# A four-layer kernel: split scores in fp32r for the 32-head attention, and phase 2 with its two sequences out of step

### What is the reference?

```python
def _L2_xattn_ref(q, k, v, Wq, Wk, Wv, Wfc, bfc):        # q, k, v: (8, 128, 256)
    qh = (q @ Wq.T).reshape(N, S_, 32, 8).transpose(0, 2, 1, 3)
    kh = (k @ Wk.T).reshape(N, S_, 8, 8).transpose(0, 2, 1, 3)
    vh = (v @ Wv.T).reshape(N, S_, 8, 8).transpose(0, 2, 1, 3)
    kh = jnp.repeat(kh, 4, axis=1)
    vh = jnp.repeat(vh, 4, axis=1)
    score = jnp.einsum('bhqd,bhkd->bhqk', qh, kh) / math.sqrt(8)
    attn = jax.nn.softmax(score, axis=-1)
    out = jnp.einsum('bhqk,bhkd->bhqd', attn, vh)
    out = out.transpose(0, 2, 1, 3).reshape(N, S_, 256)
    return out @ Wfc.T + bfc

x = x + _L2_xattn_ref(_layernorm(x), ctx, ctx, ...)
x = x + _L2_ffn_ref(_layernorm(x), ...)      # 4-bit weights and a low-rank part, relu
x = x + _L3_xattn_ref(_layernorm(x), ctx, ...)   # a decaying scan over ctx, its mean, a layer norm
x = x + _L3_ffn_ref(_layernorm(x), ...)      # 16 experts, the best 2 of each row
```

### What does the change do?

Keys and queries of the attention are split into a part rounded to fp32r and the remainder, and the parts are stacked on the partitions, three blocks of 32 rows: the projections write each of them three times (`wkp2` and `wqp2` are padded accordingly, now two halves t of four key heads each). Rows 0 to 31 hold the rounded key and rounded query, rows 32 to 63 the rounded key and the remainder of the query, rows 64 to 95 the remainder of the key and the rounded query; rows 96 to 103 take the negated maxima, in two parts too. Each score product is one fp32r matmul with 512 columns. The two query halves are copied by ScalarE and the remainder is made by VectorE. The eight row maxima go to a small tile first and are spread and split after the last. The loop over turns is taken apart: `l2x` of one sequence is woven with `rest` of the other. Tiles for the split parts lie where the 4-bit weights were loaded.

```diff
         def paired(eng, name, l2x, rest):
-            with eng.Fori(0, TURNS) as i:
-                weave(name, ("l2x0", l2x(i, 0)), ("l2x1", l2x(i, 1)))
-                weave(name, ("rest0", rest(i, 0)), ("rest1", rest(i, 1)))
+            weave(name, ("l2x", l2x(0, 0)))
+            with eng.Fori(0, TURNS - 1) as i:
+                j = (i + 1, -1)
+                weave(name, ("rest", rest(i, 0)), ("l2x", l2x(j, 1)))
+                weave(name, ("rest", rest(j, 1)), ("l2x", l2x((i, 1), 0)))
+            weave(name, ("rest", rest(TURNS - 1, 0)), ("l2x", l2x(TURNS - 1, 1)))
+            weave(name, ("rest", rest(TURNS - 1, 1)))
...
+            w.keys = halves[:, n:n + 1024].rearrange("p (t g k) -> p t g k", t=2, g=4)        # F32R
+            w.queries = halves[:, n + 1024:n + 2048].rearrange("p (t q) -> p t q", t=2)       # F32R
+            w.k0 = halves[:, n + 2048:n + 2304].rearrange("p (t k) -> p t k", t=2)            # F32R
+            w.tops = halves[:, n + 2304:n + 3328].rearrange("p (t n) -> p t n", t=8)          # F32R
...
 # TensorE, l2x
-                mm(b[3][:, 0:P], [(wkp2[:, c, :], w.ct[:, c, :]) for c in range(DC)]).then_inc(st("cross_k", p), 1)
+                for t in range(2):
+                    ins = mm(b[3][:, t * P:(t + 1) * P], [(wkp2[:, c, t, :], w.ct[:, c, :]) for c in range(DC)])
+                ins.then_inc(st("cross_k", p), 1)
...
-                for r in range(4):
-                    ins = mm(b[1][:, r * P:(r + 1) * P], [(wqp2[:, c, r, :], w.hT[:, c, :]) for c in range(DC)])
-                ins.then_inc(st("cross_q", p), 1)
+                for t in range(2):
+                    for r in range(4):
+                        ins = mm(b[t][:, r * P:(r + 1) * P], [(wqp2[:, c, 4 * t + r, :], w.hT[:, c, :]) for c in range(DC)])
+                    ins.then_inc(st("cross_q", p), 1)
...
-                    ins = pe.matmul(b[j][:], w.big2[:, r * P:(r + 1) * P],
-                                    kexp[p][:, half:half + 4, :], start=True, stop=True)
+                    pe.matmul(b[TOP_BANK[k % 4]][:], w.queries[:, t, r * P:(r + 1) * P], w.keys[:, t, :, :],
+                              start=True, stop=True).then_inc(st("gqa_s", p), 1)
...
-                for r in range(4):
-                    ins = pe.transpose(b[0][:, r * P:(r + 1) * P], w.big2[:, 512 + r * P:512 + (r + 1) * P], ident[:])
-                ins.then_inc(st("cross_wide0", p), 1)
+                for t in range(2):
+                    for r in range(4):
+                        ins = pe.transpose(b[t][:, r * P:(r + 1) * P], w.tops_f32[:, 4 * t + r, :], ident[:])
+                    ins.then_inc(st("cross_wide1", p), 1)
...
-                    pe.matmul(b[EXP_BANK[f % 2]][:], kexp[p][:, g, :], w.big2[:, 0:512], start=True, stop=True)\
+                    pe.matmul(b[EXP_BANK[f % 2]][:], w.keys[:, f // 4, f % 4, :], w.queries[:, f // 4, :], start=True, stop=True)\
                         .then_inc(st("gqa_pT", p), 1)
...
 # ScalarE, l2x
+                copy(w.k0, b[3][:, 0:D].rearrange("p (t k) -> p t k", t=2)).then_inc(st("split_k", p), 1)
...
-                copy(w.big2[:, 0:512], b[1][:], float(8 ** -0.5)).then_inc(st("cross_qs", p), 1)
+                for t in range(2):
+                    act.wait_ge(st("cross_q", p), nth(i, 2, TURNS + t))
+                    copy(w.queries[:, t, :], b[t][:], float(8 ** -0.5)).then_inc(st("split_q", p), 1)
+                for t in range(2):
+                    yield
+                    act.wait_ge(st("cross_wide1", p), nth(i, 2, TURNS + t))
+                    copy(w.queries[96:128, t, :], b[t][96:128, :]).then_inc(st("split_q", p), 1)
...
 # VectorE, l2x
-                for g in range(8):
-                    ins = dve.tensor_scalar(kexp[p][:, g, :], b[3][:, 0:P], ksel[:, g:g + 1], ksel[:, 8 + g:9 + g], ALU.mult, ALU.add)
+                K.after(K.done(dve.tensor_tensor(w.k0[64:96], b[3][64:96, 0:D].rearrange("p (t k) -> p t k", t=2),
+                                                 w.k0[64:96], ALU.subtract)))
+                for g in range(4):
+                    ins = dve.tensor_scalar(w.keys[:, :, g, :], w.k0, ksel[:, g:g + 1], ksel[:, 4 + g:5 + g], ALU.mult, ALU.add)
                 ins.then_inc(st("cross_keys", p), 1)
+                for t in range(2):
+                    yield
+                    dve.wait_ge(st("split_q", p), nth(i, 4, t))
+                    dve.scalar_tensor_tensor(w.queries[32:64, t, :], b[t][32:64, :], float(8 ** -0.5), w.queries[32:64, t, :],
+                                             ALU.mult, ALU.subtract).then_inc(st("cross_qs", p), 1)
...
-                    dve.tensor_reduce(tops, b[j][:].rearrange("p (j g k) -> p j g k", j=2, g=2), AX, ALU.max, negate=True)\
-                        .then_inc(st("gqa_max", p), 1)
-                yield
-                dve.wait_ge(st("cross_wide0", p), nth(i, 1, TURNS))
-                dve.wait_ge(st("cross_qs", p), nth(i, 1, TURNS))
-                dve.tensor_tensor(w.big2[:, 0:512], w.big2[:, 0:512], b[0][:], ALU.add).then_inc(st("cross_wide1", p), 1)
+                    top = dve.tensor_reduce(w.den[:, 4 * k:4 * k + 4], heads(b[TOP_BANK[k % 4]][:]), AX, ALU.max, negate=True)
+                    if k < 4:
+                        top.then_inc(st("gqa_max", p), 1)
+                K.after(K.done(top))
+                top = w.den.rearrange("p (t g) -> p t g", t=8)
+                K.after(K.done(dve.tensor_scalar(w.tops[:, :, 96:100], top, 1.0, None, ALU.mult)))
+                dve.tensor_tensor(w.tops[:, :, 100:104], top, w.tops[:, :, 96:100], ALU.subtract)\
+                    .then_inc(st("cross_wide0", p), 1)
```

More of the change, by code:

```diff
@@ L44 @@
         back1=(48.08, 50.27, 106.97),
[L45 to L48, removed]
+        rest=(5.45, 28.83, 33.45, 38.17),
+        l2x=(3.4,),
     ),
     pe=dict(
-        front0=(2.45, 8.54, 9.67, 15.64, 17.39, 18.35, 19.84, 20.8, 21.47, 21.83, 23.43, 24.78, 27.58, 28.65, 51.34,
+        front0=(1.97, 8.54, 9.67, 15.64, 17.39, 18.35, 19.84, 20.8, 21.47, 21.83, 23.43, 24.78, 27.58, 28.65, 51.34,
             52.41, 76.89, 79.38, 88.59, 92.45, 95.31, 97.29, 99.2, 101.2),
@@ L61 @@
             80.71, 83.18, 83.72, 84.7, 89.58, 91.55, 92.09, 95.02, 96.95, 97.49, 100.42, 101.44, 103.38, 109.26),
[L62 to L69, removed]
+        rest=(1.35, 10.94, 14.12, 17.38, 21.52, 26, 39.51),
+        l2x=(0, 5.88, 7.01, 12.92, 13.34, 13.58, 13.82, 16.19, 16.48, 16.78, 17.08, 20.53, 25.43, 25.73, 26.98,
+            28.5, 28.77, 28.86, 29.78, 29.86, 30.48, 30.57, 31.19, 32.68, 33.19, 33.46, 33.54, 34.47, 35.17,
+            36.26, 38.91, 39.98),
     ),
     act=dict(
-        front0=(4.15, 9.02, 16.87, 18.51, 19.48, 20.95, 23.95, 28.03, 51.79, 57.09, 59.91, 78.06, 93.97, 94.69,
+        front0=(3.2, 9.02, 16.87, 18.51, 19.48, 20.95, 23.95, 28.03, 51.79, 57.09, 59.91, 78.06, 93.97, 94.69,
             98.39, 100.27, 102.27, 104.19),
-        front1=(1.64, 6.96, 12.22, 13.17, 14.16, 15.12, 17.84, 21.86, 48.53, 52.81, 55.63, 70.28, 79.23, 79.96,
+        front1=(1.17, 6.96, 12.22, 13.17, 14.16, 15.12, 17.84, 21.86, 48.53, 52.81, 55.63, 70.28, 79.23, 79.96,
             85.63, 87.51, 89.31, 91.1),
@@ L81 @@
             98.66, 101.59),
[L82 to L85, removed]
+        rest=(2.48, 12.53, 16.34, 19.45),
+        l2x=(1.5, 6.36, 11.09, 21.19, 21.87, 25.88, 26.61, 28.92, 29.63, 30.33, 31.04, 31.75, 33.61, 34.32,
+            35.41, 39.36),
     ),
@@ L98 @@
             61.07, 63.42, 66, 73.85, 75.48, 78.94, 81.95, 83.03, 85.84, 90.19, 93.64, 105.47, 107.74, 111.79),
[L99 to L102, removed]
+        rest=(3.25, 7.98, 8.41, 25.58, 29.63, 34.25, 38.96, 39.96),
+        l2x=(1.23, 5.3, 5.73, 11.97, 12.77, 13.55, 14.34, 15.11, 15.88, 16.65, 17.41, 18.18, 18.95, 33.34, 38.02,
+            41.14),
     ),
@@ L156, in build @@
         hmask0 = sb("hmask0", [P, 8])
-        ksel = sb("ksel", [P, 16])
+        ksel = sb("ksel", [P, 8])
         PAIRS, PARTS = 16884, 12288
@@ L165, in build @@
         ARENA = 48700 - PAIRS
-        arena = sb("arena", [P, ARENA])
+        HALVES = 6656
+        with nc.sbuf_tensor("arena", [P, ARENA], F32) as arena:
+            pass
+        sb("arena_front", [P, ARENA - HALVES])
+        halves = sb("halves", [P, HALVES], F32R)
         used = [0]
@@ L225, in build @@
         HQ, HKV, HD = 16, 4, 128
-        EXP_BANK = (1, 0)
+        EXP_BANK, TOP_BANK = (0, 1), (2, 3, 0, 1)
         wq1, wk1, wv1, wo1 = take(DC, HQ * HD), take(DC, HKV * HD), take(DC, HKV * HD), take(HQ, D)
@@ L274, in build @@
         hid = [pairs[:, PARTS + k * 512:PARTS + (k + 1) * 512] for k in range(2, 4)]
-        wq2, wk2, wkp2, wv2, wo2 = take(DC, D), take(DC, 64), take(DC, P), take(DC, 64), take(DC, D)
-        wqp2 = take(DC, 4, P)
+        wq2, wk2, wkp2, wv2, wo2 = take(DC, D), take(DC, 64), take(DC, 2, P), take(DC, 64), take(DC, D)
+        wqp2 = take(DC, 8, P)
         bo2 = take(D)
-        kexp = [take(8, P) for _ in range(PAIR)]
```

(121 more changed lines are left out.)

### Where does the old version spend its time?

One profiled execution on the slowest core, in us unless ns is written; L12 is line 12 of the kernel. 1 busy time (PEld: TensorE's weight loads), 2 busy tenths in 40 slices (PEclk: granted clock), 3 DMA queues, 4 the chain that ended last, 5 costly groups with the idle time before them and its releaser, 6 DMA issues.

```text
span 1784.1 us, 20534 instructions
## 1 busy us (share of the span) xinstructions
PE 1415.7 (79%) x6680; PEld 988.1 (55%) x6680; DVE 1125.3 (63%) x2692; ACT 544.9 (31%) x1311; POOL 331.9 (19%) x278
## 2 busy tenths in 40 slices
PE   3388873888737887478869999998878796986998
PEld 2155551556415654256558888884442535455887
DVE  6875648755487545866367777784372625436777
ACT  2244431544215432263322322321212121121322
POOL 1020010200112001110054454420010101005441
PEclk9699995999859997699979999998989898997999
DMA  9300000000000000000081111110000000000110
GB/s 307 107 7 0 1 1 0 6 0 0 1 0 6 0 0 1 0 0 0 0 216 48 50 44 47 32 44 1 7 0 6 0 0 6 0 0 27 45 35 24
DMA packets 59356, 47.62 MB, mean 27 GB/s; under 512 B 6896, under 2 KB 56464, under 8 KB 58672
## 3 DMA queue, kind: packets, MB, share of 16 engines
q1 hardware_dynamic: 59312, 47.16, 8.8%
HBM read 46.09 MB, written 1.05 MB: 26 GB/s over the span
## 4 chain that ended last, share of the span: by engine, by line
PE 60%; issue 18%; DVE 16%; ACT 3%; POOL 2%; DMA 0%; DVEq 0%; SPq 0%; POOLq 0%
PE bank L673 41%; PE bank L849 5%; PE bank L1002 4%; PE bank L1009 3%; PE bank L987 3%; ACT pairs L1076 2%; POOL pairs L611 2%; PE bank L834 1%; DVE pairs L1564 1%; DVE pairs L1339 1%; DVE pairs L1345 1%; DVE pairs L1338 1%; PE bank L698 1%; DVE pairs L1576 1%; DVE pairs L1468 1%
## 5 line engine op out<-in xcount | busy, mean ns | idle before, releaser
L673 PE MATMUL bank<-parts 128*128 128x512 f32 (+1 forms) x2400 | 427.5, 341 | 19.2 <-DVE arena L1690 13.4
L673 PEld LDWEIGHTS bank<-parts 128*128 128x128 f32 x2400 | 375.5, 193 | 71.0 <-DVE arena L1690 14.2
L1076 ACT ACTIVATE pairs<-bank 128x512 f32<-128x512 f32 (+4 forms) x280 | 149.9, 553 | 550.6 <-PE bank L673 210.7
L611 POOL TENSOR_TENSOR pairs<-pairs,neg_half 128x1 f32<-128x1 f32 x104 | 61.8, 594 | 1138.6 <-DVE pairs L1346 1138.6
L673 PE MATMUL bank<-arena,pairs 128*128 128x512 f32 (+3 forms) x640 | 225.3, 503 | 30.6 <-ACT pairs L1076 21.6
L673 PE MATMUL bank<-pairs 128*128 128x128 f32 (+1 forms) x704 | 175.7, 393 | 15.4 <-ACT pairs L1076 10.6
L673 PEld LDWEIGHTS bank<-arena,pairs 128*128 128x128 f32 (+1 forms) x640 | 112.3, 182 | 122.4 <-issue 72.3
L1722 DVE SCALAR_TENSOR_TENSOR x_sb<-bank,arena,x_sb 128x256 f32<-128x256 f32 x400 | 165.9, 478 | 21.1 <-PE bank L673 19.7
L849 PE MATMUL bank<-arena,pairs 128*128 128x256 f32 x512 | 121.4, 386 | 18.8 <-ACT pairs L1076 18.8
L579 POOL TENSOR_TENSOR parts<-arena,ones 128x768 fp32r<-128x768 f32 x50 | 93.4, 1869 | 199.3 <-PE bank L673 192.1
L673 PEld LDWEIGHTS bank<-pairs 128*128 128x128 f32 x704 | 103.7, 211 | 45.8 <-issue 31.1
(11 more groups left out here) (171 smaller groups left out, 1783.8 us busy)
## 6 DMA issues: line engine op xcount, KB each, us to landing
arena<-L_ffn_weg SPq DMA_DIRECT2D x32, 128.0 KB, 2.2
arena<-L_ffn_weu SPq DMA_DIRECT2D x32, 128.0 KB, 2.3
arena<-L_ffn_wed SPq DMA_DIRECT2D x32, 128.0 KB, 2.3
arena<-L_ffn_W SPq DMA_DIRECT2D x2, 1024.0 KB, 5.9
arena<-ctx SPq DMA_DIRECT2D x16, 128.0 KB, 2.2
arena<-L_xattn_Wq SPq DMA_DIRECT2D x1, 2048.0 KB, 14.5
arena<-L_xattn_Wo SPq DMA_DIRECT2D x1, 2048.0 KB, 17.2
arena<-L_ffn_wq SPq DMA_DIRECT2D x1, 2048.0 KB, 10.6
```

What stands on the lines that cost most here:

```text
L611: ins = pool.tensor_tensor(w.st[:, 2:3], w.st[:, 1:2], neg_half[:, 0:1], ALU.pow)
L673: ins = pe.matmul(o, l, r, start=(k == 0), stop=(k == len(pairs) - 1))
L1076: return act.activation(o, src, ACT.Copy, scale=scale)
```

### How long did it take before?

| | |
|---|---|
| median of 3 runs | 1786.85 us |
| the profiled execution, its own time | 1786.04 us |
| its span | 1784.1 us |
| granted TensorE clock, mean | 0.902 |
| PE (matmul) busy | 1415.7 us, 79% |
| PEld (weight load) busy | 988.1 us, 55% |
| DVE busy | 1125.3 us, 63% |
| ACT busy | 544.9 us, 31% |
| POOL busy | 331.9 us, 19% |

### What was predicted before the run?

TensorE was taken to bound the part shortened. Seven slots of 42 us plus 34 and 28 at the ends made phase 2 356 us against 406, 50 less, so 1738 us, 8 times in 10 between 1720 and 1766.

### Faster or slower?

Faster: a run takes 4.3% less time than it did.

The changed kernel takes 1709.28 us, the median of 4 runs (1706.64 to 1710.69), against 1785.68 us for the kernel before beside it: a ratio of 0.9571, 95% interval 0.955 to 0.9591, or 76 us less. The profiled execution took 1706.64 us, with a span of 1704.6.

A forecast was written before the change was run, and what follows sets the result against it.

The forecast's parts named there:

- the split into less work and filled idle time: Phase 2: TensorE's turn falls from 82 to about 68 us, and overlapping two sequences fills idle time, 77 us before.
- Score products of 512 columns in one fp32r pass instead of two f32 passes: Attention, per turn: 32 passes at 0.23 us, busy 7.4 us instead of 32.4; 25 us less, nearer 20 allowing for overlap.
- Added projections and transposes: Attention, per turn: some 40 more passes of 128 columns and 8 more transposes, about 6 us of TensorE.
- The ends alone: Phase 2's first attention alone, estimated at 34 us, and last second stage alone, 28 us from half its busy times in series.
- The slot: One sequence's attention beside the other's second stage, 7 times: at least 34 us of TensorE, taken as 42 for dependent steps.
- The way to the other side: In-order queues wait for both chains, clock stays low: slots 51 us, phase 2 419, kernel 1800; chance of slower 0.07.

### Why the kernel became faster, and why the prediction was too high

The prediction was a gain of 49 us, to 1738 us with a range down to 1720. The measured time is 1709.3, a gain of 76: the direction held, and so did the split into less work and filled idle time, but the term for one slot, in which one sequence's attention runs beside the other's second stage, was mis-sized by enough to leave the range.

The main cause of the gain is TensorE's work. The seven slots in which one sequence's attention runs beside the other's second stage take 37.4 us each, of which TensorE is busy 32.5. With the stacked halves declared f32, so that each score product is two passes and nothing else changes, TensorE's work in a slot is 42.9 us, the slot 46.9 us, and the kernel takes 0.9947 of the time before instead of 0.9571. The passes are therefore worth 3.8% (67 us) within the new staging. One half at a time, the way from the kernel before runs so: the overlap alone takes off 17 us, the added projections, transposes and splitting put back 7 (from 0.9906 to 0.9947), and one pass instead of two takes off 67, which makes 77 against the 76 measured. With the new attention in the old loop, sequences in step, the kernel took 1739.4 us (0.9746, some 45 us less than before); with the old attention in the new loop 1767.1 us (0.9906, some 17 us less). The two alone make 62 us, together they make 76, so each is worth more beside the other: 14 us by these times, each of which is known to some 4 us, and 9 us by the lengths of phase 2 (406 us before, 356 and 384 with one half each, 325 with both).

Point by point:

- Score products of 512 columns in one fp32r pass instead of two f32 passes: forecast at 0.23 us each and nearly 20 us less for the two sequences of a turn. It held: with only the type set back to f32, TensorE's work in a slot rises by 10.4 us, 20.8 for two sequences. Busy time for the products went from 32.4 us to 12.8; the forecast 7.4 for what remains was too low as a busy time, since most of them now stand alone among other work and a lone one is busy for 0.50 us. The Trainium skill's page "FP8 and Floating Point Precision" (section TensorE Precision Notes) says that true FP32 takes four passes through the array; the trace agrees in the ratio, 0.86 us for an f32 product against 0.22 for an fp32r one, which is 3.9, but it records the f32 product as two matmuls of 0.43 us and not as four.
- Added projections and transposes: forecast at 6 us a turn, and TensorE's turn at 68 us. The added work measured 6.3 us: 42.9 against 39.7 us in a slot, stacked halves in f32 against the old attention. In step the turn measured 272 / 4 = 68.0. In the slots it is 2 x 32.5 = 65, lower than forecast, and not through the new products: with the old attention too, work for two sequences went from 82 us in step to 79.5 in the slots. The granted clock, below, is part of that.
- The ends alone: 34 and 28 us forecast; about 35 and 28 in the windows. They held as times, partly by luck: the 28 was half of the second stage's busy times laid end to end, while in the window the engines are busy for 32 us in all (TensorE 13.27, VectorE 12.91, ScalarE 3.48, GpSimd 2.33) and overlap.
- The slot: 42 us forecast, 37.4 measured, over seven slots 32 us. This is the step that failed. I had set the floor of a slot at 34 us of TensorE and then added 8 us, because the dependent steps of one attention are about as long as the slot and would hold up the queue; no row stood behind the 8 us. The runs showed 32.5 us of work and 5 us of idle time. With the old f32 attention out of step the idle time in a slot was 6 us, with the f32 halves 4 us, with half of the feed-forward products left out 6 us: over work from 29 to 43 us it is 4 to 6 us. In the changed kernel it is a handful of short waits that come back in every slot, the longest (1.9 us a slot, at most 2.3) for the scaling of a layer norm on VectorE, and not a wait as long as the chain would make it. Of the 32 us, 7 x 3 = 21 were the idle time and 7 x 1.5 = 10.5 the work. By the kernel's time 1738 was 29 us too high.
- The way to the other side, slots of 51 us because the in-order queues wait for both chains, did not happen: the slowest slot took 40 us, and the granted clock over the slots was 0.96. The longest wait for a layer norm in a slot is 2.3 us where it was 7.4 in the old loop; with steps of the other sequence in the queue, TensorE has work in between.

The chain is not far off, all the same. With 3.2 us of work taken from each slot the slot fell by only 2.1 us, and the wait of the maxima's transposes for VectorE's reductions went from 0.5 to 1.4 us a slot. With the two-pass products, where TensorE has the most to do, the idle time was 4 us and this wait does not show. That the next microseconds taken from TensorE's attention here will bring less than their length as well is an expectation: the one run with less work took it from the second stage.

Why the two halves help each other: in step, the shorter attention leaves the second stage as it was, about 36 us with 20 to 23 of TensorE, so phase 2 keeps 84 us of idle time. Out of step, that stage's waits are covered by the attention. Before, phase 2 had 77 us of idle time; with the old attention out of step 61 (384 - 323); with the new attention in step 84; with both 58. The wait of TensorE's transposes for the scaled rows of a layer norm follows it. These are its lines over phase 2 (us in total, times, the longest), in the same order; the line numbers differ from kernel to kernel, and the 9.7 us stand outside the slots, in the parts where one sequence runs alone:

```profile
PE bank L698 <- DVE pairs L1351: 49.8, 16, 7.4
PE bank L670 <- DVE pairs L1323: 32.0, 10, 9.7
PE bank L690 <- DVE pairs L1353: 57.5, 20, 7.4
PE bank L710 <- DVE pairs L1373: 28.0, 10, 9.7
```

The Trainium skill's page "Perfetto Trace Analysis" (section Optimization Strategy) advises to interleave regimes in which different engines are the busiest. The traces agree: in the old loop TensorE was busy for 59.29 of 65 us in the attention and 21.63 of 36 us in the second stage, where VectorE was the busier engine with 23.65 us.

A smaller part is TensorE's granted clock. In the old loop it was 0.86 to 0.89 over a second stage and 0.92 to 0.97 over an attention stage, and in step with the new attention 0.83 to 0.90 and 0.90 to 0.92; out of step the seven slots have 0.96. Over all of phase 2 it is 0.91 before, 0.89 in step with the new attention and 0.93 after. This goes into the busy time itself, which was 272 us in step and 267 out of step. The slots themselves differ by it, from 36 us with 30.79 busy at a clock of 1.00 to 40 us with 34.37 busy at 0.91. In the changed kernel's slowest slot these are TensorE's rows of the timeline (start, us, engine, line, operation, idle time before it in brackets):

```profile
1326.93 0.66 PE L710 MATMUL bank<-ident,pairs 128*128 128x128 f32 x2 [2.34 <-DVE pairs L1373]
1328.06 6.58 PE L685 MATMUL bank<-pairs,arena 128*128 128x128 f32 x32 [0.47 <-ACT pairs L1090]
```

and these are the same steps two slots later:

```profile
1403.24 0.44 PE L710 MATMUL bank<-ident,pairs 128*128 128x128 f32 x2 [2.30 <-DVE pairs L1373]
1404.15 3.84 PE L685 MATMUL bank<-pairs,arena 128*128 128x128 f32 x32 [0.47 <-ACT pairs L1090]
```

The same 32 passes take 6.58 us in one and 3.84 in the other. How much of the gain the clock makes was not isolated by a run; between the loops, TensorE's busy time in phase 2 falls by 5 us with the new attention (272 to 267) and by 6 with the old one (329 to 323).

### What carries over to other kernels?

Where one engine has most of the work and two independent threads are woven in its queue, estimate the stretch as that engine's work plus the idle time that is left where both threads wait, and not with a margin taken from the length of one thread's chain: here it was work plus 4 to 6 us over a range of 29 to 43 us of work, and toward the lower end the idle time grew (5 us at 32.5, 6 at 29.3). Put a stage that is dense on the bottleneck engine beside one that is thin on it, rather than two dense ones and then two thin ones. Changes that shorten the dense work and changes that fill the gaps should be priced together: alone these two gave 45 and 17 us, together 76.

### What did the runs show of the hardware?

- An f32 matmul of 512 columns is two recorded matmuls, 0.43 us each when they follow one another: in the kernel with the halves in f32, eight took 3.60 us and four 1.88, so four more cost 1.72. An fp32r one is a single matmul of 0.22 us: in the changed kernel four of them back to back took 1.17 us and one alone 0.50, so three more cost 0.67. The first two of these rows are from the former kernel, the others from the latter:

```profile
1260.93 3.60 PE L1002 MATMUL bank<-halves 128*128 128x512 f32 x8
1276.32 1.88 PE L1016 MATMUL bank<-halves 128*128 128x512 f32 x4
1260.83 1.17 PE L1002 MATMUL bank<-halves 128*128 128x512 f32 x4
1271.08 0.50 PE L1016 MATMUL bank<-halves 128*128 128x512 f32 x1
```

- Waits of nearly the same length had different results for the granted clock. These windows of the changed kernel are of 3 us; in both slots TensorE was nearly idle in the one at 1324 and 1401 us, and only in the first did the clock go to 0.50 (1.2 of 2.4 GHz), where it stayed for about 6 us of dense work:

```profile
1321.00:1324.00 3.00, 2.79 (x22) 2.67 (x22) 1.79 (x7) 0.78 (x3) 0.00 (x0) 1.00 0.00 0
1324.00:1327.00 3.00, 0.66 (x7) 0.47 (x6) 2.70 (x12) 0.62 (x2) 0.91 (x2) 1.00 0.15 44
1327.00:1330.00 3.00, 2.53 (x11) 2.13 (x12) 2.93 (x10) 0.38 (x1) 0.28 (x1) 0.50 0.00 0
1330.00:1333.00 3.00, 3.00 (x16) 3.00 (x16) 1.14 (x4) 0.60 (x1) 0.00 (x0) 0.50 0.00 0
1333.00:1336.00 3.00, 2.56 (x16) 2.08 (x15) 0.88 (x2) 0.87 (x2) 0.00 (x0) 0.86 0.00 0
...
1398.00:1401.00 3.00, 2.94 (x24) 2.67 (x22) 1.97 (x7) 0.63 (x3) 0.00 (x0) 1.00 0.00 0
1401.00:1404.00 3.00, 0.44 (x2) 0.21 (x2) 2.69 (x12) 0.89 (x3) 1.19 (x2) 1.00 0.15 44
1404.00:1407.00 3.00, 2.85 (x25) 2.85 (x26) 2.93 (x11) 0.70 (x2) 0.00 (x0) 1.00 0.00 0
```
